# A graph network on one core: maxima and normalisation to ScalarE, splits to the vector engine, sums to POOL, and root steps with two buffers

## The diff under test

In node phases 1 and 2 the maximum with zero goes from the vector engine to ScalarE. In node phase 2 the residual is added by POOL, the moments are taken two groups later by the vector engine, inverse deviation and scale are found per group (ScalarE, then six small operations on POOL), and ScalarE normalises each group, five steps behind; before, all of that was done once at the end, with the normalisation shared by the vector engine and POOL. The splits' subtractions go from POOL to the vector engine, all seven groups after node phase 1, the last two after node phase 0 (POOL keeps five, `POOL_SPLITS`). The root steps use two buffers for the transposed rows and two for the product, and the transposes of the next group are issued ahead of the product of this one. The stores of the output follow three steps behind instead of after the last group.

```diff
# vector engine
             def node_phase(l):
-                for h in range(NG):
-                    ... rows of group h
-                    if l == 1:
-                        nc.vector.tensor_scalar(yw, yw, 0.0, None, ALU.max).then_inc(n["y_done"], 1)
-                    else:
-                        link(nc.vector.scalar_tensor_tensor(yw, yw, 0.0, x_sb[:, h * GW:(h + 1) * GW, :], ALU.max, ALU.add))
-                        moments(yw, h * GW).then_inc(n["var_done"], 1)
-                if l == 2:
-                    newton(NW).then_inc(n["scale_done"], 1)
-                    for h in range(0, NG, 2):
-                        normalise(nc.vector, h).then_inc(n["out_done0"], 1)
+                for h in range(NG + 2):
+                    if h < NG:
+                        ... rows of group h
+                    if l == 2 and h >= 2:
+                        dve.wait_ge(n["sum_done"], n["past"]["sum_done"] + h - 1)
+                        moments(windows(root[:, (h - 2) * GW * F:(h - 1) * GW * F]), (h - 2) * GW).then_inc(n["var_done"], 1)
...
+            def splits(l, h0):
+                for h in range(h0, NG + 1):
+                    if h < NG:
+                        rest(l, h)
+                    if h > h0:
+                        last_part(l, h - 1)
...
                 message_sums()
+                splits(0, POOL_SPLITS)
                 clear_agg(0)
                 ordered12(1)
                 node_phase(1)
+                splits(1, 0)
# POOL
-            def normalise_odd_groups():
-                for h in range(1, NG, 2):
-                    normalise(nc.gpsimd, h).then_inc(n["out_done1"], 1)
+            def last_sum(h):
+                pool.wait_ge(n["y_done"], n["past"]["y_done"] + h + 1)
+                nc.gpsimd.tensor_tensor(yw, yw, xw, ALU.add).then_inc(n["sum_done"], 1)
+            def last_scale(h):
+                pool.wait_ge(n["rstd"], n["past"]["rstd"] + h + 1)
+                link(nc.gpsimd.tensor_scalar(rs[:, 3, c], mv[:, c, 1], EPS, None, ALU.add))
+                link(nc.gpsimd.tensor_tensor(rs[:, 3, c], rs[:, 3, c], rs[:, 2, c], ALU.mult))
+                link(nc.gpsimd.tensor_scalar(rs[:, 3, c], rs[:, 3, c], 0.5, -1.5, ALU.mult, ALU.add))
+                link(nc.gpsimd.tensor_tensor(rs[:, 3, c], rs[:, 1, c], rs[:, 3, c], ALU.mult))
+                link(nc.gpsimd.tensor_scalar(rs[:, 2, c], rs[:, 3, c], -1.0, None, ALU.mult))
+                nc.gpsimd.tensor_tensor(rs[:, 3, c], mv[:, c, 0], rs[:, 3, c], ALU.mult).then_inc(n["scale_done"], 1)
+            def last_step(h):
+                if h < NG:
+                    last_sum(h)
+                if h >= 3:
+                    last_scale(h - 3)
...
-                for h in range(NG + 1):
-                    if h < NG:
-                        rest(0, h)
-                    if h:
-                        last_part(0, h - 1)
+                for h in range(POOL_SPLITS + 1):
+                    if h < POOL_SPLITS:
+                        rest(h)
+                    if h:
+                        last_part(h - 1)
                 for l, table in ((1, x1_dram), (2, h1_dram)):
-                    if l == 2:
-                        ... rest(1, h), last_part(1, h - 1) for all groups
                     all_stored(pool, node[l - 1])
                     far_steps(pool, lambda i, u: far_gather(l, table, i, u))
# ScalarE
+                    if l and h >= 0:
+                        positive_rows(l, h)
+                    if l == 2 and g >= 3:
+                        inverse_deviation(n, g - 3, (g - 3) * GW)
+                    if l == 2 and g >= 5:
+                        normalise(g - 5)
...
+            def normalise(h):
+                act.wait_ge(n["scale_done"], n["past"]["scale_done"] + h + 1)
+                for w in range(h * GW, (h + 1) * GW):
+                    y = root[:, w * F:(w + 1) * F]
+                    ins = nc.scalar.activation(y, y, ACT.Identity, bias=rs[:, 3, w:w + 1], scale=rs[:, 2, w:w + 1])
+                ins.then_inc(n["out_done"], 1)
...
+            def roots(l, path):
+                if l == 1 and split:
+                    for h in range(NG):
+                        positive_rows(1, h)
+                        first_part(1, h)
+                transposed(l, 0, path)
                 for h in range(NG):
+                    if h + 1 < NG:
+                        transposed(l, h + 1, path)
+                    if l == 0 and split and h == 1:
+                        middle_part(0, NG - 2)
+                        first_part(0, NG - 1)
+                    if l == 0 and split and h == 3:
+                        middle_part(0, NG - 1)
+                    if l == 1 and split:
+                        middle_part(1, h)
+                    root_rows(l, h)
# TensorE
+                turn(0)
                 for h in range(NG):
+                    if h + 1 < NG:
+                        turn(h + 1)
+                    to = wide(3 - 3 * (h % 2))
                     pe.wait_ge(n["yt_sb"], n["past"]["yt_sb"] + h + 1)
-                    if h >= 1:
-                        pe.wait_ge(n["root_done"], n["past"]["root_done"] + h)
+                    if h >= 2:
+                        pe.wait_ge(n["root_done"], n["past"]["root_done"] + h - 1)
```

More of the change, by code:

```diff
@@ L77, in gnn_program @@
     ROOM = 19 * P
+    POOL_SPLITS = 5
     HALVES = ((0, 10), (10, 19))
@@ L190, in gnn_program @@
         nS = act_buf[:, :, :].rearrange("p b c -> p (b c)")[:, 0:2 * GW * F].rearrange("p (b c) -> p b c", b=2)
+        yTs = {"ordered": (yT, dst_hi[:, :].rearrange("p (w f) -> p w f", f=F)), "general": (yT, weight.rearrange("p (w f) -> p w f", f=F))}
         def copies(l):
@@ L279, in gnn_program @@
         shared = {n: sem(f"node_{n}") for n in """stored0 stored1 copies_loaded0 copies_loaded1 copies_loaded2 pairs_summed copies_summed
-            agg_sb nt_psum nt_soft ssp out_psum sum_done var_done rstd scale_done out_done0 out_done1 rows_psum row_done
+            agg_sb nt_psum nt_soft ssp out_psum sum_done var_done rstd scale_done out_done rows_psum row_done
             y_done yt_psum yt_sb root_psum root_done""".split()}
@@ L288, in counted_before @@
             past = {n: l * each.get(n, 0) for n in shared}
-            past.update({"rows_psum": NG * max(l - 1, 0), "row_done": NG * max(l - 1, 0), "var_done": NG * min(l, 1), "rstd": NG * min(l, 1)})
+            past.update({"rows_psum": NG * max(l - 1, 0), "row_done": NG * max(l - 1, 0), "var_done": NG * min(l, 1), "rstd": NG * min(l, 1),
+                         "sum_done": NG * min(l, 1)})
             for k in range(3):
@@ L414, in scattered @@
             eng.wait_ge(added[0][v % 4], 64 * (2 * k + v // 4 + 1 - ago))
[L416 to L421, removed]
         def all_stored(eng, n):
@@ L565, in store @@
                 if l == 2:
-                    sp.wait_ge(n[f"out_done{h % 2}"], n["past"][f"out_done{h % 2}"] + h // 2 + 1)
+                    sp.wait_ge(n["out_done"], n["past"]["out_done"] + h + 1)
                 else:
@@ L618, in node_traffic @@
                     load_copies(l, 0)
-                lead = NG if l == 2 else 3
+                lead = NG if l == 2 and summed else 3
                 for g in range(1, NG + lead):
@@ L732, in sum_pairs, with rest, last_part @@
                     nc.gpsimd.tensor_tensor(c[:, 0:2], c[:, 0:2], c[:, 2:4], ALU.add).then_inc(n["pairs_summed"], 1)
[L734 to L739, removed]
+            def rest(h):
+                pool.wait_ge(s["split0"], h + 1)
+                if h >= 2:
+                    pool.wait_ge(s["split2"], h - 1)
+                nc.gpsimd.tensor_tensor(windows(split_temp[h % 2]), layer_rows(0, h), xs[:, 0, h * GW:(h + 1) * GW, :],
                                         ALU.subtract).then_inc(s["rest"], 1)
-            def last_part(l, h):
-                pool.wait_ge(s["split1"], NG * l + h + 1)
+            def last_part(h):
+                pool.wait_ge(s["split1"], h + 1)
                 nc.gpsimd.tensor_tensor(xs[:, 2, h * GW:(h + 1) * GW, :], windows(split_temp[h % 2]), xs[:, 1, h * GW:(h + 1) * GW, :],
@@ L760, in far_gather, with link @@
                     ).then_inc(arrived[u], 16)
-            def normalise_odd_groups():
-                n = node[2]
-                pool.wait_ge(n["scale_done"], n["past"]["scale_done"] + 1)
-                for h in range(1, NG, 2):
-                    normalise(nc.gpsimd, h).then_inc(n["out_done1"], 1)
+            def link(ins):
+                chain[0] += 1
+                ins.then_inc(s["chainp"], 1)
+                pool.wait_ge(s["chainp"], chain[0])
+            def last_sum(h):
+                n = node[2]
+                yw, xw = windows(root[:, h * GW * F:(h + 1) * GW * F]), x_sb[:, h * GW:(h + 1) * GW, :]
+                pool.wait_ge(n["y_done"], n["past"]["y_done"] + h + 1)
+                nc.gpsimd.tensor_tensor(yw, yw, xw, ALU.add).then_inc(n["sum_done"], 1)
+            def last_scale(h):
```

(156 more changed lines are left out.)

## The program it belongs to

```python
# layer 0
h = x @ W_in + b_in
Wij = (ssp(f_ij @ Wf1 + bf1) @ Wf2 + bf2) * rcut_ij[:, None]
agg = segment_sum(h[src] * Wij, dst)
x = layernorm(x + ssp(agg @ Wo1 + bo1) @ Wo2 + bo2)
# layers 1 and 2: h = x, then twice
mean = segment_sum(h[src], dst) / maximum(cnt, 1)[:, None]
h = relu(mean @ Wl.T + bl + h @ Wr.T)
# end
out = layernorm(x + h)
```

## Where the time went without the edit

| | us |
|---|---|
| median of three runs | 2450.0 |
| profiled execution, its own time | 2450.63 |
| its span | 2448.9 |
| first crossing (layer 0 to 1): last group written by the vector engine | 1601.6 |
| POOL's last subtraction ends, first gather starts | 1608.1, 1608.3 |
| TensorE's first far step of layer 1 starts | 1636.4 |
| second crossing (layer 1 to 2): node phase 1 starts | 1978.8 |
| TensorE's first far step of layer 2 starts | 2046.0 |
| node phase 2 starts | 2385.0 |
| vector engine's last aggregate of node phase 2 ends (0.59 us per group) | 2423.5 |
| maximum and sum of one group on the vector engine in node phase 2, duration | 1.10 |
| POOL's normalisation of the odd groups starts | 2425.2 |

### Profiler output for the unedited kernel

How to read it: one execution, slowest core, us unless ns; L and a number is a source line. 1 busy time by engine, 2 the same in 40 slices (tenths; PEclk the granted TensorE clock), 3 DMA queues, 4 the chain that set the end, 5 groups by cost and what they waited for, 6 DMA issues and landing times.

```text
span 2448.9 us, 60923 instructions
## 1 busy us (share of the span) xinstructions
PE 2017.1 (82%) x19505; PEld 1769.4 (72%) x19505; DVE 1617.7 (66%) x4221; ACT 958.7 (39%) x1452; POOL 1496.3 (61%) x1470
## 2 busy tenths in 40 slices
PE   4677777777777777788885999869999978999993
PEld 2466666666666666667764999859999877999983
DVE  8798899899999998899995678632222251222227
ACT  1377777777777778655553011120000021000000
POOL 0077666666666667777775001177777767777762
PEclk9788899898889889987787999979999988999995
DMA  8334444444444445333233777536666633666651
GB/s 262 119 117 150 137 143 147 143 141 140 146 146 141 142 145 164 98 86 87 84 85 116 270 274 271 199 102 221 223 216 217 210 131 107 223 221 216 218 162 54
DMA packets 184616, 396.15 MB, mean 162 GB/s; under 512 B 75367, under 2 KB 105669, under 8 KB 178239
## 3 DMA queue, kind: packets, MB, share of 16 engines
q1 hardware_dynamic: 139455, 300.74, 37.1%
q0 software_dynamic: 45056, 94.07, 11.9%
HBM read 257.42 MB, written 137.20 MB: 161 GB/s over the span
## 4 chain that ended last, share of the span: by engine, by line
PE 57%; DVE 15%; issue 11%; ACT 10%; POOL 4%; DMA 2%; DVEq 1%; ACTq 0%; POOLq 0%; SPq 0%
PE ps L1803 20%; PE ps L1883 7%; PE ps L1650 6%; PE ps L1787 5%; PE ps L1742 4%; PE ps L1680 3%; ACT middle L870 3%; PE ps L1628 2%; ACT root L890 2%; ACT middle L868 2%; PE ps L1656 2%; POOL ring L757 2%; DVE aggT L1141 1%; DVE aggT L1295 1%; DVE early L1315 1%
## 5 line engine op out<-in xcount | busy, mean ns | idle before, releaser
L721 POOL DMA_INDIRECT m_dram<-early,add_idx x832 | 872.5, 1049 | 454.6 <-issue 433.5
L1803 PE MATMUL ps<-middle,early 128*128 128x256 bf16 x4998 | 572.1, 274 | 0.0
L1803 PEld LDWEIGHTS ps<-middle,early 128*128 128x128 bf16 x4998 | 493.3, 101 | 55.6
L1372 DVE TENSOR_TENSOR aggT<-ps,aggT 128x32 f32 x576 | 110.6, 192 | 468.5 <-PE ps L1787 408.0
L1650 PE MATMUL ps<-early,wf 21*128 21x128 f32 x1664 | 273.4, 310 | 114.4 <-DVE middle L1242 48.0
L1650 PEld LDWEIGHTS ps<-early,wf 21*128 21x128 f32 x1664 | 231.5, 211 | 171.2 <-issue 133.0
L757 POOL DMA_INDIRECT ring<-h_dram,idx_stage x288 | 272.5, 946 | 87.6 <-issue 84.4
L757 POOL DMA_INDIRECT ring<-x_dram,idx_stage x288 | 272.3, 946 | 87.6 <-issue 83.0
L1680 PE MATMUL ps<-wf,middle 128*128 128x128 f32 x1664 | 280.7, 323 | 0.0
L1656 PE MATMUL ps<-ring,early 32*128 32x128 f32 x1664 | 276.6, 312 | 0.0
L1680 PEld LDWEIGHTS ps<-wf,middle 128*128 128x128 f32 x1664 | 250.2, 230 | 15.8 <-issue 5.2
(11 more groups left out here) (230 smaller groups left out, 3590.1 us busy)
## 6 DMA issues: line engine op xcount, KB each, us to landing
middle<-a_dram SPq DMA_DIRECT2D x102, 768.0 KB
a_dram<-root SPq DMA_DIRECT2D x119, 448.0 KB
root<-m_dram SPq DMA_DIRECT2D x33, 1254.0 KB, 5.8
middle<-a_dram SPq DMA_DIRECT2D x34, 832.0 KB
aggT<-m_dram SPq DMA_DIRECT2D x16, 1254.0 KB, 6.4
ring<-h_dram SPq DMA_DIRECT2D x832, 16.0 KB
m_dram<-early,add_idx POOLq DMA_INDIRECT x832
early<-in_edge_weight SPq DMA_DIRECT2D x103, 128.0 KB
```

The lines of the kernel that those rows point to most:

```text
L721: nc.gpsimd.indirect_dma_start(out=m_dram[:, :], out_offset=bass.IndirectOffsetOnAxis(ap=add_idx[:, v, j:j + 1], axis=0), in_=msg[:, v % 4 ...
L1803: ins = nc.tensor.matmul(ps[:, 1 - u // 4, 0:SPAN], xs[:, k, w, :], a_ring[:, w, :], start=w == 0 and k == 0, stop=w == NW - 1 and k == 2)
```

## Timing with the edit

New time over old: 0.990, so faster.

The kernel takes 2429.55 us after the change (median of four runs, 2425.15 to 2433.65) against 2449.85 us before in the same session: 20.3 us less, a ratio of 0.990 with a 95% interval of 0.9884 to 0.9917.

What follows compares the result with a forecast made beforehand. It took POOL's gathers, counted from each layer's first gather, to limit the far stages, and a serial tail the end. Gains of 8 + 2.5 + 17, about 27 us, gave 2423 us, range 2413 to 2438.

Steps and rivals of the forecast that it cites:

- The sum, about 27 us and 2423 us: Whole kernel: 8 us second crossing, 2.5 us first crossing and 17 us end, giving 2423 us.
- That a far stage's end moves with its first gather: Far stages after the first two node phases: POOL's gathers limit, so their first start counts, not when TensorE is ready.
- the subtractions cost nothing once they left POOL's path: Second crossing: with splits on the vector engine, gathers wait only for the last store; no slowing of gathers was counted.
- The second crossing, 8 us: Before layer 2's gathers: vector engine rows done by about 2002, ScalarE's maximum and store near 2007 against 2015.57; gain 8 us.
- The maximum of 2.22 us per group: Second crossing: the vector engine's maximum, taken beside POOL's work, whose removal should let its rows finish by about 2002.
- The first crossing, 2.5 us: Last group written at 1601.6, first gather at 1608.3; with about 4 us for the store, 2.5 us are left to gain.
- The end, 17 us: Last node phase: last moments near 2419, then about 4 us instead of 18.5 to the end of normalisation; gain 17 us.
- The vector engine's part: Last node phase: vector engine keeps 3.9 us per group with a lag of two groups, last moments near 2419.
- about 4 us instead of 18.5: Last node phase: time for inverse deviation, scale and ScalarE's normalisation after the vector engine's last moments.
- about as much per group as the vector engine: Last node phase: ScalarE's work per group, set against the vector engine's 3.9 us.
- POOL's chain of six small operations: Slow case, last node phase: these or ScalarE's work bring a group to 8 us, seven groups lose 28 us; slower 0.04.

## Afterwards

### Why the prediction was right in its total and wrong in two of its terms

The main cause of the gain is the last node phase. From its first product to the end of the span it took 63.9 us before and 49.4 us after, 14.5 us less; with that phase alone put back as before it took 63.9 us again, and the kernel 2445.0 us instead of 2429.6, 8.5 us under the kernel before as timed beside it, where the full change had gained 20.3.

**The sum, about 27 us and 2423 us: 20.3 us and 2429.55 us.** Direction and range held. Two terms of the sum failed, one in a far stage and one at the end. In the profiled run the stretches gave 4.5 us net for the second crossing with its far stage (8 were counted), 0.2 us for the first (2.5) and 14.5 us for the end (17).

**That a far stage's end moves with its first gather: half right.** The prediction counted layer 2 from its first gather and took its length as given. The gathers do limit it: with the accumulator cleared by POOL, TensorE's far steps began 8.8 us sooner behind the first gather, and the stage took 374.0 us, against 373.8 without that edit. But the length did not stay. It was 369.3 us before and 373.8 after, and with the subtractions on POOL again it was 369.5 us. So the step that failed is that the subtractions cost nothing once they left POOL's path; moving them cost 4.3 (373.8 less 369.5) of the 9.0 us that the crossing gained.

Where the time went shows in the gathers. They usually start 1.248 us apart; after the change their first steps were 4.4 us longer in all, and with the subtractions on POOL again 0.05 us. Of the 4.4 us, 3.0 are gathers that began while a subtraction ran on the vector engine: they took up to 1.59 us instead of 0.94, and all 40 such long gathers in the six kernels with the change ended 0.81 to 0.82 us after the end of that subtraction. The other 1.4 us are one gap, 1.67 us instead of 0.30 between the first gather and the second, while the vector engine was idle for its first 1.26 us. It has nearly that length, 1.61 to 1.67 us, in all five kernels with these subtractions on the vector engine, and it is back at 0.30 us with them on POOL. Its cause stays open.

The Trainium skill, page "SBUF — State Buffer", section "Who interferes with whom", states that a vector-engine instruction with two inputs in SBUF contends with a GpSimd instruction that reads SBUF. The trace agrees, as far as these subtractions go: they have two SBUF inputs, the gather reads its indices from SBUF, and in the kernel that did the first subtraction of each group twice it took 1.80 us instead of 0.94 when it began 0.09 us behind one of them. The same section tells of a probe in which such an operation did not stall a DMA issued by GpSimd; here, where the DMA is an indirect gather, the measurement decides: 3.0 us were lost in such gathers. Which of the accesses is held was not measured.

**The second crossing, 8 us: 9.0 us.** ScalarE's maximum ended at 2005.2 and the gathers waited for nothing but the store, as forecast. The crossing itself, from the first product of node phase 1 to the first gather, went from 37.0 to 28.0 us; with the subtractions on POOL again it took 35.6 us, so 7.6 of the 9.0 us are theirs. The maximum of 2.22 us per group that the prediction read is that of the last group; the seven took 0.63 to 2.23 us.

**The first crossing, 2.5 us: 3.1 us** between the last group written and the first gather (6.8 to 3.7 us). Layer 1's far stage, from its first gather to the first product of node phase 1, gave back 2.9 us of it in the profiled run. 1.0 us of that is again in gathers beside the vector engine's last splits (1.50 and 1.44 us instead of 0.94). Another 1.7 us is the clock of TensorE: its last 39 products took 6.09 us there and 4.42 before, with a granted clock of 0.72 in the last 4 us, after it had waited 1.29 us for the last gather. Five further kernels with the same far stage 1 took 371.1 to 371.9 us for it, 0.6 to 1.4 more than the 370.5 before, so this second part belongs to that run. No experiment changed this crossing.

```profile
1976.00:1980.00 4.00, 3.83 (x25) 2.75 (x23) 0.03 (x1) 0.00 (x0) 0.00 (x0) 0.72 0.00 0
```

This row of the stretches has length, busy time of TensorE, its weight loads, vector engine, ScalarE and POOL, then the granted clock, DMA share and GB/s. 0.72 of full speed is a stretch that lies partly at 1.2 and partly at 2.4 GHz.

**The end, 17 us: 14.5 us.** The figures of the prediction itself give 19 us, not 17: the normalisation ended at 2442.0 and was to end 4 us behind 2419. The vector engine's part came as forecast: its last aggregate ends 33.7 us after the first product instead of 38.6. The step that failed is that inverse deviation, scale and normalisation take "about 4 us instead of 18.5" behind it: they took 11.3 us. ScalarE was said to have about as much per group as the vector engine; it has a little more (in steady state 4.2 us from one normalisation to the next, against 3.75), and it normalises five steps behind, so when the moments ended at 2415.9 us four groups of 2.7 to 2.8 us were left, the first of them just begun. With the last two groups normalised by the vector engine, the last write came 3.9 us earlier within the phase, and the phase ended 2.1 us earlier. POOL's chain of six small operations, which the prediction feared, takes 0.20 to 0.27 us each, under 2 us per group. In the other direction the stores after the last write take 4.4 us instead of 6.9, which the prediction left out. So the last write came 12.0 us earlier and the stores gave 2.5 us more; that the term lies as near to 17 as it does is luck, as its parts missed in both directions.

### What to carry to other kernels

When work is moved off an engine that issues gathers, look at what the receiving engine does during those gathers: 4.3 of the 9.0 us gained here at the start were lost again, most of it in gathers that began while a subtraction with two SBUF inputs was running. A serial tail (moments, then scale, then normalisation, then stores) that was cut into groups paid here, but its new end is the busiest engine plus the lag of its last stage in groups: count what is still queued when the engine ahead of it has finished. Follow a gain from stretch to stretch between events of the limiting queue, not by the total alone.

### What the runs showed that was not expected

- The vector engine seems to lose by POOL's subtractions too. In the kernel before, the maximum of a 128 x 896 group took it 0.63 us for the first group of node phase 1, with no subtraction of POOL beside it, and 2.22 us for the last, which began 0.14 us behind one. The last normalisation of node phase 0 took 5.13 us for its seven windows beside two such subtractions, and 3.45 us after the change beside one. No experiment took this apart.
- A gather delayed by the vector engine is a matter of phase: with the first subtraction of each group done twice, a gather beside the doubled subtraction kept its 0.94 us, and one that began just behind a single subtraction took 1.80 us. What counts is how much is left of the subtraction that runs when the gather begins; one that started during the gather did not move it.
- The edge stage of layer 0, whose code is the same in all seven kernels, ends at different times: the first message comparison behind it starts at 1340.1 us in the profile before, and between 1340.8 and 1346.5 in the six others. The four timed runs of the changed kernel lie 8.5 us apart (2425.15 to 2433.65). So differences of a few us are read here from stretches within one trace; where this spread comes from was not tried.
